# Index bounds of the indirect transfers in a graph-attention layer

**Trace summary.** One profiled execution on the slowest core, in us unless ns is written; L12 is line 12 of the kernel. 1 busy time (PEld: TensorE's weight loads), 2 busy tenths in 40 slices (PEclk: granted clock), 3 DMA queues, 4 the chain that ended last, 5 costly groups with the idle time before them and its releaser, 6 DMA issues. The chain is left out here.

```text
span 1710.2 us, 17022 instructions
## 1 busy us (share of the span) xinstructions
PE 808.7 (47%) x4486; PEld 658.8 (39%) x4486; DVE 1086.6 (64%) x1940; ACT 528.7 (31%) x805; POOL 1323.4 (77%) x1199
## 2 busy tenths in 40 slices
PE   2988898899888853343322222222223222222000
PEld 2777686778777643232322211222222112222000
DVE  2566576657666688888886666566555555666800
ACT  2555464455554322323221111111112112221200
POOL 6777777777777787777777777777777777777775
PEclk9899899899999755555555555555555555555555
DMA  2244334334334311101111101001011101110000
GB/s 83 79 125 124 113 110 131 115 106 132 110 109 120 87 35 25 27 22 24 24 25 24 24 23 23 22 22 24 23 23 23 23 22 23 23 23 20 17 20 15
DMA packets 59955, 91.65 MB, mean 54 GB/s; under 512 B 22750, under 2 KB 32129, under 8 KB 59896
## 3 DMA queue, kind: packets, MB, share of 16 engines
q0 software_dynamic: 37664, 35.87, 9.9%
q1 hardware_dynamic: 22232, 55.01, 9.8%
HBM read 55.09 MB, written 38.48 MB: 55 GB/s over the span
## 5 line engine op out<-in xcount | busy, mean ns | idle before, releaser
L377 POOL DMA_INDIRECT gathered<-in_x_dram,idx_now x672 | 774.9, 1153 | 211.4 <-issue 194.4
L384 POOL DMA_INDIRECT out_dram<-gathered,out_idx_now x280 | 306.7, 1095 | 89.4 <-issue 85.5
L516 PE MATMUL psT<-ident,gathered 128*128 128x128 f32 x392 | 85.4, 385 | 577.2 <-POOLq L394 577.2
L526 PE MATMUL psC<-xT,center 128*128 128x512 f32 x448 | 251.6, 695 | 135.4 <-ACT xT L598 134.4
L516 PEld LDWEIGHTS psT<-ident,gathered 128*128 128x128 f32 x392 | 68.7, 206 | 580.2 <-POOLq L394 454.2
L552 PEld LDWEIGHTS psH<-ones_pair,squares 128*128 128x128 f32 x1568 | 281.8, 222 | 0.0
L540 PE MATMUL psH<-w_pair_edge,relu 128*128 128x136 f32 (+1 forms) x896 | 244.0, 378 | 50.8 <-ACT relu L603 50.8
L552 PE MATMUL psH<-ones_pair,squares 128*128 128x2 f32 x1568 | 249.0, 228 | 0.0
L598 ACT COPY xT<-psT 128x896 f32<-128x896 f32 x112 | 100.1, 894 | 433.9 <-PE psT L516 433.9
L540 PEld LDWEIGHTS psH<-w_pair_edge,relu 128*128 128x128 f32 x896 | 175.0, 247 | 89.8 <-ACT relu L603 82.2
L847 DVE TENSOR_REDUCE part<-work 128x14 f32<-128x896 f32 x28 | 30.4, 1086 | 254.2 <-ACT work L654 254.2
(11 more groups left out here) (154 smaller groups left out, 1330.3 us busy)
## 6 DMA issues: line engine op xcount, KB each, us to landing
nodes<-in_x_dram SPq DMA_DIRECT2D x55, 448.0 KB, 3.9
out_dram<-done_rows SPq DMA_DIRECT2D x55, 448.0 KB, 2.8
gathered<-in_x_dram,idx_now POOLq DMA_INDIRECT x672, 2.5
out_dram<-gathered,out_idx_now POOLq DMA_INDIRECT x280, 2.2
attr<-in_edge_attr_dram SPq DMA_DIRECT2D x28, 98.0 KB
gathered<-in_x_dram,row_idx POOLq DMA_INDIRECT x112, 2.5
out_dram<-gathered,scatter_idx POOLq DMA_INDIRECT x112, 2.1
attr<-in_edge_attr_dram SPq DMA_DIRECT2D x28, 13.1 KB
```

What stands on the lines that cost most here:

```text
L377: group(lambda k: nc.gpsimd.indirect_dma_start(out=gathered[:, slot, k, :], out_offset=None, in_=x[:, :], in_offset=bass.IndirectOffsetOnA ...
L384: group(lambda k: nc.gpsimd.indirect_dma_start(out=out[:, :], out_offset=bass.IndirectOffsetOnAxis(ap=index[:, k:k + 1], axis=0), in_=gath ...
L516: last = nc.tensor.transpose(psT[:, m * P:(m + 1) * P], rows[:, 2 * m:2 * m + 2, :].rearrange("p j f -> p (j f)"), ident[:, :])
L526: last = nc.tensor.matmul(psC[:, a:b], center[:, :], xT[:, u.ring, a:b], start=True, stop=True)
```

**Starting point.**

| | us |
|---|---|
| time, median of 3 runs (lowest to highest) | 1715.44 (1711.66 to 1717.82) |
| span of the profiled execution (its own time was not taken apart from it) | 1710.2 |
| GpSimd busy | 1323.4 (77%) |
| VectorE busy | 1086.6 (64%) |
| TensorE matmul busy | 808.7 (47%) |
| ScalarE busy | 528.7 (31%) |
| gathers, 672 + 112 instructions, busy | 774.9 + 118.5 |
| scatters, 280 + 112 instructions, busy | 306.7 + 116.8 |
| TensorE's transposes idle until a report of GpSimd's queue | 577.2 |

**Computes.**

```python
h = jnp.maximum(_layernorm(x), 0.0)
h = (h @ W_node).reshape(n, H, HD)                     # n = 100000, H = 4, HD = 16
attn = a_src_node[src] + a_dst_node[dst] + edge_attr @ W_edge
attn = jnp.where(attn >= 0, attn, NEG_SLOPE * attn)
attn_max = jnp.zeros((n, H), attn.dtype).at[dst].max(attn)
attn = jnp.exp(attn - attn_max[dst])
attn = attn / (jnp.zeros((n, H), attn.dtype).at[dst].add(attn)[dst] + EPS_SOFTMAX)
out = jnp.zeros((n, H, HD), h.dtype).at[dst].add(h[src] * attn[:, :, None]).reshape(n, OUT_DIM)
y = out + h.reshape(n, OUT_DIM)
return x + layernorm(y) * ln_gamma + ln_beta
```

**Modification.** The gathers are started without a bound for their indices. The scatters keep theirs, and it is read from a register that is set once ahead of everything, where before each transfer had a register move of its own.

```diff
         def _(pool):
+            top_row = pool.to_reg(N - 1)
+
             def group(transfer, meanwhile, at):
...
                     out=gathered[:, slot, k, :], out_offset=None, in_=x[:, :],
-                    in_offset=bass.IndirectOffsetOnAxis(ap=index[:, k:k + 1], axis=0),
-                    bounds_check=N - 1, oob_is_err=False).then_inc(rows_gathered[slot], 16), meanwhile, at)
+                    in_offset=bass.IndirectOffsetOnAxis(ap=index[:, k:k + 1], axis=0)).then_inc(rows_gathered[slot], 16), meanwhile, at)
...
                     in_=gathered[:, slot, k, :], in_offset=None,
-                    bounds_check=N - 1, oob_is_err=False).then_inc(rows_scattered[slot], 16), meanwhile, 4)
+                    bounds_check=top_row, oob_is_err=False).then_inc(rows_scattered[slot], 16), meanwhile, 4)
...
                 out=out[:, :], out_offset=bass.IndirectOffsetOnAxis(ap=fix_idx[:, 0:1], axis=0),
-                in_=fix_row[:, :], in_offset=None, bounds_check=N - 1, oob_is_err=False).then_inc(fix_scattered, 16)
+                in_=fix_row[:, :], in_offset=None, bounds_check=top_row, oob_is_err=False).then_inc(fix_scattered, 16)
```

**Outcome.** Faster: a run takes 4.3% less time than it did.

The kernel takes 1642.59 us in the median (1634.84 to 1643.73) against 1715.44 us (1711.66 to 1717.82): a ratio of 0.9572, 95% interval 0.9551 to 0.9594, or 73 us less. The profiled execution's span went from 1710.2 to 1633.0 us; the trace after is that of the lowest of its runs (1634.84), so what is read from the two traces adds up to 77 us and not to 73.

The account below looks back on a forecast made before the run. GpSimd's transfers were taken to bound both passes. Moves count nothing and scatters stay; 784 gathers save 0 to 57 ns each, likeliest next to nothing, hence 1711 us, range 1670 to 1720.

Parts of the forecast that it names:

- What limits the kernel: Both passes: GpSimd's transfers bound the kernel, 198.6 of 200 us and 296 of 300 with 0.30 us between two transfers.
- The moves are off the path: GpSimd's queue: 1,177 register moves of 29 ns run some 19 us ahead, worth nothing; on the path, 34 us.
- The scatters stay as they are: Scatter transfers: they gain nothing, since the moves removed from them are worth nothing.
- The price of the bound: Inside each gather, 997 ns median: comparing 128 indices with the bound, priced by no row; likeliest next to nothing.
- the other case: Gathers: if the bound check costs 30 ns, 784 x 0.03 = 24 us are saved, giving 1692 us.
- The sum: Whole kernel: what one gather saves comes off the end 784 times; forecast 1711 us, lower end for up to 57 ns.
- a wait behind transfers in flight: Longest gather, 2942 ns: read as such a stall; more stalls or a longer way, 20 ns each, 1731 us; slower 0.07.

**Why the prediction was wrong.**

The prediction was that next to nothing changes, 1711 us with a range of 1670 to 1720; measured were 1642.6 us, 73 us less than before and below the range.

**What limits the kernel: right.** GpSimd starts its transfers one behind the other, and busy time plus 0.30 us for each fills a stretch of 300 us in the second pass: 296 us before, 298.5 after. So what a transfer saves came off the end.

**The moves are off the path: right but for some 6 us.** The prediction said that the 1,177 register moves of 29 ns run ahead of the engine and are worth nothing, not 34 us. With the moves gone and every bound kept the kernel took 1707.4 us beside 1714.9, ratio 0.9967 (0.9946 to 0.9988). The usual gap between transfers stayed 0.30 us; the trace shows the gain mostly where the queue had waited, after copies of indices (0.80 to 0.82 us for 0.87 to 0.89) and once at a gap of 2.67 us, which no run explains.

**The scatters stay as they are: right.** They kept a bound, and their median was 982 ns with the bound read from one register as with a move for each.

**The price of the bound: this term failed first.** The prediction had no row for what the engine pays for a bound and took as likeliest that it pays next to nothing; 30 ns was its guess for the other case. The bound costs 53 ns of a gather's 997, 41.6 us for 784 gathers. With the bound put back on every gather they took 997 ns again, and where only the 280 gathers of the loop that scatters went without, 940 and 997 ns stood in the same kernel. By itself this would have given some 1674 us, inside the range, and with the 6 us of the moves 1668, at its edge.

**The sum: this step failed too, and took the time well out of the range.** What one gather saves, 784 times, was the whole sum, and its lower end, 57 ns a gather, was 1670 us. That left out what a change of length does to the beat, that is, to how the instructions of GpSimd and VectorE fall against each other in time. Some 30 us more came from gathers that VectorE no longer holds up: a gather that began while VectorE scanned or added waited for the end of that instruction, and the last 280 gathers lost 55.4 us so before, 25.4 after. The trace before held the sign of it: a mean of 1153 ns against a median of 997, and gathers of 2.87 us beside a scan of 2.28 us. The prediction read the longest gather, 2942 ns, as a wait behind transfers in flight, while it began 0.20 us into a scan; and it counted with the median alone. That the beat does this, and not the lack of a bound, was shown with the kernel before and all its bounds: one unused copy of 0.17 us on VectorE in each chunk, which moves the scan by some 0.2 us, made it 30 us faster (1684.7), with 20 us fewer hold-ups in the last 280 gathers; and four such copies in the kernel after made it 12 us slower (1655.0), with 8 us more there. Gathers without a bound are held up as long as others when they begin at the same place: one that began 0.17 us into a scan took 2.87 us.

The main cause of the 73 us is the missing bound of the gathers: with only this, and the scatters as before, the kernel took 1647.3 us, 68 us less. About 42 us of it are the shorter gathers, and most of the rest is the beat of the second pass that they happen to bring: luck of this kernel, which a small shift in time makes larger or smaller.

**What to carry to other kernels.**

Where one engine issues a long row of equal instructions and limits the kernel, price the instruction by its variants, not only the work in the queue around it: here 1,177 register moves that ran ahead cost some 6 us, while the bound inside the instruction cost 53 ns each of 784 times. Compare the mean of a group with its median; where they differ, as here by 15%, look in the timeline at what the long ones run beside, for this share can go or come with a shift in time, and a gain read from one kernel's total may be partly luck of the beat. Before believing a gain of a few per cent in such a kernel, shift one engine by some tenths of a microsecond and see whether it stays.

**What the runs showed of the hardware.**

- An indirect gather of 128 rows took 997 ns of GpSimd with a bound on its indices and 944 ns without, in the median of the traces before and after; with the bound read from a register set once, instead of by a move of its own, it was 997 ns too.
- A gather that VectorE's scan holds up ends a fixed time after the scan, wherever in the scan it began: nearly always 0.80 to 0.81 us before (2.87 us from 1015.77, scan ended at 1017.83), 0.75 to 0.76 us in the kernel after (from 1011.38, scan ended at 1013.49; from 1130.82, scan ended at 1132.05). The difference is again the price of the bound. Behind the addition of line 842 it was 0.87 us.
- Only a transfer that begins behind the scan's start is held up by it. With one unused copy of 0.17 us more on VectorE in each chunk of the kernel after, a gather began at 1011.59, the scan at 1011.62, and both took their usual time side by side, 0.95 and 2.28 us. In the kernel after without that copy, the 20 transfers that began up to 0.30 us ahead of a scan took at most 1.02 us. The rule of the Trainium skill's page "SBUF — State Buffer" ("SBUF: two separate sides"), by which the first to start holds the pair for its whole instruction and the other fully blocks, is met by a transfer that comes second, and not by this scan, which came second and did not wait.
- In the kernel before, the queue's moves ran well ahead of the engine: after the last move of a gather, at 1547.2 us, 13 more gathers started, the last of them at 1566.0.
